# Re-placing ScalarE's work in the loading pass of a stream-mixing kernel

**Trace summary.** One profiled execution on the slowest core, in us unless ns is written; L12 is line 12 of the kernel. 1 busy time (PEld: TensorE's weight loads), 2 busy tenths in 40 slices (PEclk: granted clock), 3 DMA queues, 4 the chain that ended last, 5 costly groups with the idle time before them and its releaser, 6 DMA issues. The chain is left out here.

```text
span 3872.0 us, 100478 instructions
## 1 busy us (share of the span) xinstructions
PE 3520.9 (91%) x33384; PEld 2542.0 (66%) x33384; DVE 3356.5 (87%) x5333; ACT 2675.0 (69%) x5398; POOL 2668.5 (69%) x2449
## 2 busy tenths in 40 slices
PE   7868748899999999999999999999999999888685
PEld 6423134477778878787787778778777777763231
DVE  7789343299999999999999999999999999787890
ACT  5665457567767877777777777777777777567554
POOL 0012200199999999999999999999999999700111
PEclk9989879899999999999999999999999999999897
DMA  9549898622123112212212211311221111295498
GB/s 305 195 147 313 250 330 299 181 64 64 42 47 75 43 42 70 53 40 69 59 40 56 68 47 32 82 53 40 60 64 42 42 37 39 70 318 187 157 296 231
DMA packets 397753, 450.14 MB, mean 116 GB/s; under 512 B 83341, under 2 KB 215053, under 8 KB 396941
## 3 DMA queue, kind: packets, MB, share of 16 engines
q1 hardware_dynamic: 310686, 372.04, 32.7%
q10 hardware_dynamic: 86576, 71.84, 5.7%
HBM read 291.24 MB, written 152.57 MB: 115 GB/s over the span
## 5 line engine op out<-in xcount | busy, mean ns | idle before, releaser
L1687 POOL TENSOR_TENSOR scan_ch<-scan_hs,scan_c_bc 128x512 f32<-128x512 f32 x2048 | 2529.6, 1281 | 194.7 <-DMA scan_c_bc<-projected 120.4
L1648 DVE TENSOR_TENSOR_SCAN scan_hs<-scan_decay,scan_h_last,scan_bx 128x512 f32<-128x512 f32 x2048 | 2439.3, 1258 | 27.4 <-PE scan_bx L1730 25.2
L1511 ACT ACTIVATE scan_decay<-scan_neg_dt,scan_a_pos 128x512 f32<-128x512 f32 x2048 | 1405.7, 711 | 0.2 <-DVE scan_hs L1648 0.2
L1730 PE MATMUL scan_bx<-scan_b_diag,scan_u_time 64*128 64x128 f32 x16384 | 1197.6, 286 | 23.7 <-DVE scan_hs L1648 17.1
L1756 PE MATMUL scan_acc<-spare_spare,scan_ch 128*128 128x128 f32 x8192 | 1190.5, 282 | 13.2 <-POOL scan_ch L1687 9.0
L1730 PEld LDWEIGHTS scan_bx<-scan_b_diag,scan_u_time 64*128 64x128 f32 x16384 | 1001.9, 188 | 288.9 <-DVE scan_hs L1648 156.7
L1756 PEld LDWEIGHTS scan_acc<-spare_spare,scan_ch 128*128 128x128 f32 x8192 | 883.4, 141 | 256.0 <-POOL scan_ch L1687 90.0
L573 POOL TENSOR_TENSOR ffn_pre_blk<-ffn_const,ffn_ms_pre 128x128 f32<-128x128 f32 x64 | 28.0, 439 | 398.3 <-PE ffn_xp L706 260.8
L1481 ACT ACTIVATE scan_ln1p<-scan_work 128x512 f32<-128x512 f32 x128 | 76.7, 599 | 312.1 <-PE scan_work L1707 312.1
L722 PE MATMUL ffn_yp<-ffn_wb,ffn_y_slots 128*128 128x512 f32 x512 | 249.0, 632 | 8.9 <-ACT ffn_y_slots L894 8.9
L580 POOL TENSOR_TENSOR ffn_mix_blk<-ffn_const,ffn_ms 128x32 f32<-128x32 f32 x256 | 56.1, 250 | 224.8 <-PE ffn_op L757 131.4
(11 more groups left out here) (235 smaller groups left out, 3716.2 us busy)
## 6 DMA issues: line engine op xcount, KB each, us to landing
carried_rows<-x_dram SPq DMA_DIRECT2D x32, 1024.0 KB, 6.5
ffn_ring<-x_dram SPq DMA_DIRECT2D x32, 1024.0 KB, 5.9
carried_rows<-x SPq DMA_DIRECT2D x32, 1024.0 KB, 8.9
normed<-project_xT ACTq DMA_DIRECT2D x8, 4096.0 KB, 19.7
spare_spare<-normed SPq DMA_DIRECT2D x128, 256.0 KB, 2.8
scan_x_blk<-x SPq DMA_DIRECT2D x128, 256.0 KB, 2.8
x<-scan_o_sb ACTq DMA_DIRECT2D x128, 256.0 KB, 2.2
ffn_rows<-x SPq DMA_DIRECT2D x32, 1024.0 KB, 6.2
```

What stands on the lines that cost most here:

```text
L1511: A.activation(decay[:, n % RSLOTS, :], neg_dt[:, j % 2, :], ACT.Exp, scale=a_pos[:, j % DT, n:n + 1]).then_inc(s["decay"], 1)
L1648: V.tensor_tensor_scan(hs[:, n % HSLOTS, :], decay[:, n % RSLOTS, :], bx[n // 2 % 2][:, n % 2::2], h_last[:, j % DT, n:n + 1], ALU.mult, A ...
L1687: POOL.tensor_tensor(ch[:, n % GSLOTS, :], hs[:, n % HSLOTS, :], c_bc[:, par, n, :], ALU.mult).then_inc(s["scaled"], 1)
L1730: mm = PE.matmul(bx[p % 2][:, first:first + P], u_time[rows, j % 2, a, :], b_diag[rows, par, p, a, :, :].rearrange("p t e -> p (t e)"), st ...
```

**Timings so far.**

| what | before |
|---|---|
| time, median of 3 runs | 3871.27 us (3859.86 to 3875.84) |
| profiled execution: its own time, its span | 3873.82 us, 3872.0 us |
| granted TensorE clock, mean | 0.955 |
| PE, DVE, ACT, POOL busy | 3520.9, 3356.5, 2675.0, 2668.5 us |
| L853 row sums, L867 row squares in the first 480 us (48 each) | 28.1 us, 32.5 us |
| VectorE idle ahead of L1046, until the logarithm, whole run | 49.0 us in 20 waits |

**Reference program.**

```
x = x + 0.5 * ffn(layernorm(x))      # stage ffn1
x = x + attn(layernorm(x))           # projection and a state scan, untouched by the change
x = x + 0.5 * ffn(layernorm(x))      # stage ffn2

def ffn(x):                          # 4096 tokens, 4 streams of 512
    logits = x * rsqrt(mean(x * x) + eps) @ W.T + base   # 16 residual, 4 pre, 4 post per token
    H_res = sinkhorn_log(res)        # 50 iterations on a 4x4 matrix per token
    H_pre, H_post = softmax(pre), softmax(post)
    y = einsum(x, H_pre) @ W_branch
    return mix(x, H_res) + y * H_post
```

**Patch.** The first half's softmax starts after pair 8 in place of pair 9, and its logits are finished there, ahead of the next pair. ScalarE's six softmax functions no longer stand in one block: the two evictions of the next pair stand between them. VectorE takes 8 early row tiles in place of 16, so ScalarE takes sums and squares of 56 in place of 48. Of these, 24 sums stand in the loading pass, four behind each pair from pair 10 on, with their discarded full-size output in an SBUF tile (`y_slots`) in place of PSUM; the other 88 operations are spread over the 16 steps of `make_y(0)`, where 96 stood. The logarithm and exponential of block 0 are served after pair 13 in place of 14, those of blocks 1 to 4 after steps 0, 4, 8 and 12 in place of 1, 6, 10 and 14.

```diff
-EARLY = 16
+EARLY = 8
 SUMMED = RH - EARLY
-FIRST_PAIRS = 10
-PER_STEP = 6
-FIRST_PLACES = {1: 1, 6: 2, 10: 3, 14: 4}
+FIRST_PAIRS = GH // 2 + 1
+PAIR_SUMS = 4
+FIRST_PLACES = {0: 1, 4: 2, 8: 3, 12: 4}
...
-                if c >= 2:
+                if c >= 2 and c != FIRST_PAIRS:
                     add_parts(c - 2)
                 if c == FIRST_PAIRS - 1:
                     values_to_tokens(0)
-                if c == FIRST_PAIRS + 1:
+                    add_parts(c - 1)
+                if c == FIRST_PAIRS + 2:
                     pre_to_rows(0)
...
-            def softmax_functions(half):
...
+            def weights_exp(half):
+                act.wait_ge(s["ask"], half * ASKS + 1)
+                A.activation(hp[:, :, :], hp[:, :, :], ACT.Exp).then_inc(s["given"], 1)
+
+            def sums_log(half, k):
+                act.wait_ge(s["ask"], half * ASKS + 2 + 2 * k)
+                A.activation(tmp[:, :, :], z[:, :, :], ACT.Exp).then_inc(s["given"], 1)
+                act.wait_ge(s["ask"], half * ASKS + 3 + 2 * k)
+                A.activation(sm[:, :, :], sm[:, :, :], ACT.Ln).then_inc(s["given"], 1)
+
+            def matrix_exp(half):
+                act.wait_ge(s["ask"], half * ASKS + 6)
+                A.activation(pr[:, :, :], z[:, :, :], ACT.Exp).then_inc(s["given"], 1)
...
-                    if r >= EARLY + len(junk):
-                        act.wait_ge(s["sums"], r - EARLY - len(junk) + 1)
-                    A.activation(junk[r % len(junk)][:, :], xh[:, r, :], ACT.Identity,
+                    places = [y_slots[:, k, :] for k in range(2)] if r < EARLY + paired else [t[:, :] for t in junk]
+                    if r >= EARLY + len(places):
+                        act.wait_ge(s["sums"], r - EARLY - len(places) + 1)
+                    A.activation(places[r % len(places)], xh[:, r, :], ACT.Identity,
                                  accum_out=m.row_sum[:, r - EARLY:r - EARLY + 1]).then_inc(s["sums"], 1)
...
-                        statistics(n * PER_STEP, (n + 1) * PER_STEP)
+                        statistics(*(paired + k * (2 * SUMMED - paired) // GH for k in (n, n + 1)))
...
             pairs = HALVES * GH // 2
+            paired = (pairs - FIRST_PAIRS - 1) * PAIR_SUMS
...
-            softmax_functions(0)
-            for c in range(FIRST_PAIRS, pairs):
+            logits_of_pair(FIRST_PAIRS - 1, 0)
+            logits_in(FIRST_PAIRS - 2)
+            weights_exp(0)
+            transposed(FIRST_PAIRS, FIRST_PAIRS % 2, 0)
+            sums_log(0, 0)
+            transposed(FIRST_PAIRS, FIRST_PAIRS % 2, 1)
+            part_in(FIRST_PAIRS - 1)
+            sums_log(0, 1)
+            matrix_exp(0)
+            for c in range(FIRST_PAIRS + 1, pairs):
                 logits_of_pair(c, c % 2)
-                if c == pairs - 2:
+                if c > FIRST_PAIRS:
+                    statistics((c - FIRST_PAIRS - 1) * PAIR_SUMS, (c - FIRST_PAIRS) * PAIR_SUMS)
+                if c == pairs - 3:
                     absorb_functions(0, 0)
...
             token_rows(V, dve, stat, m, s, 0)
-            early_rows(2, 4)
             dve.wait_ge(s["bn"], RH + EARLY)
```

More of the change, by code:

```diff
@@ L943, in _ @@
             make_y(0)
-            softmax_functions(1)
+            weights_exp(1)
+            sums_log(1, 0)
+            sums_log(1, 1)
+            matrix_exp(1)
             make_y(1)
```

**Forecast.** The prediction took ScalarE's squares, the later of two chains ending each ffn stage's first half, as the bound. Squares about 3.5 us later a stage, 7 us in all, less some TensorE lead, gave 3875 us, range 3857 to 3890.

**Outcome.** The edit hardly moved the run time (+0.45%).

| | before | after |
|---|---|---|
| time, median of 6 runs each | 3870.18 us | 3890.64 us (3883.67 to 3895.12) |
| ratio after to before | | 1.0045, 95% interval 1.0031 to 1.006 |
| span of the profiled execution | 3872.0 us | 3887.6 us |

The kernel became about 0.45% slower: the time moved the way that the prediction's sum pointed, by some 17 us (by the ratio) to 20 us (by the medians) where the sum had 4 to 7. The median lies 0.6 us above the upper end of the predicted range, 3890 us; by the ratio it would be 3889 us, just inside.

What follows compares the result with a forecast made beforehand.

Steps and rivals of the forecast that it cites:

- the prediction's sum: Both ffn stages: squares end about 3.5 us later in each, 7 us in all, less some TensorE lead.
- ScalarE's squares end later than VectorE's blocks: End of the first half: VectorE waits 3.1 us for ScalarE's squares, so the later chain, ScalarE's, counts.
- much of VectorE's wait for the logarithm would stay: VectorE after its softmax: softmax starts about 4.8 us sooner, but much of the 7.46 us wait stays.
- a pair at 7.9 us: ScalarE's pairs with four sums of 0.6 us behind the TensorE wait: estimated 7.9 us, before 5.95.
- 4.5 us of waits at the early places: Steps 4 and 8: block and functions need 26.4 us, four steps about 23.5; ScalarE waits some 4.5 us.
- about 4 us given back by eight fewer operations: First half's branch steps on ScalarE: eight fewer operations give back about 4 us.
- the start of the first branch step: After the loading pass: the last pair starts some 3.4 us later, and the first branch step with it.
- Five pairs that lose 9.5 us: Pairs from pair 10 on: at 7.9 us a pair, five lose about 9.5 us.
- ScalarE's lead at the first of these pairs: Pair 10: ScalarE enters it about 4 us sooner, having evicted one more pair inside the softmax.
- The forecast of hardly any change, within 0.5%: Whole kernel: chance of same 0.85, against faster 0.08 and slower 0.07.
- the likeliest time: Whole kernel: predicted 3875 us, range 3857 to 3890.
- slow rival: Each stage loses 10 us: sums delay pairs by full length, early places stall every block; chance of slower 0.07.

**Why the prediction was right in direction and too small in size.**

**Main cause.** The 24 row sums that moved into the loading pass stand behind ScalarE's wait for TensorE instead of inside it. Before, TensorE had no pause in such a pair and set its 5.95 us. Now it runs ahead until its transpose banks are full and then stands still for 1.80 us while ScalarE sums. So four sums of 2.45 us lengthen each pair to 8.04 us, and the first branch step starts 7.4 and 8.5 us later in the two stages. With the same sums placed ahead of the wait and all else of the change kept, a pair takes 6.64 us, the second half's weights start 5.9 us sooner in each stage, and the kernel is as fast as before (ratio 0.9991, interval 0.998 to 1.0002, where the change has 1.0045, 1.0031 to 1.006).

**Why nothing came back later.** The 24 sums left the branch steps, 14.7 us at 0.61 each, but the steps got 8 sums and 8 squares for the tiles that VectorE gave up, 10.5 us, and ScalarE waits 4 us for VectorE at the places after steps 4 and 8. From the first step to the end of the squares the stage took 107.3 and 108.4 us, before 109.2 and 106.3. So the tiles are a cost of their own, which the moved sums pay for only where they fill a wait. Each part alone shows its side. With the softmax and the tiles, and no sums in the loading pass, the kernel took 1.0028 of the time before; with the softmax and the sums, and VectorE's tiles left to it, 1.0023; with the softmax alone, 0.9994. The two costs don't add (1.0018 with both, at the old places), because the operations of the tiles fill the waits that the missing sums open: ScalarE's waits for VectorE's blocks were 5.2 us in each stage without the tiles, and 0.7 and 1.4 us with both, at the old places.

**What the prediction had right.** It said that ScalarE's squares end later than VectorE's blocks and set the second half, and VectorE still waits for them: 14.4 us, before 3.1. (That the wait grew is the work of the new places: with the old ones it is 3.1 us again.) It said that much of VectorE's wait for the logarithm would stay: the softmax began 6.1 us sooner in ffn1, and the wait for the first logarithm even grew, from 7.46 to 9.31 us. It put a pair at 7.9 us; 8.04 was measured. It had 4.5 us of waits at the early places and about 4 us given back by eight fewer operations; 4 us and 4.2 us were found, so the steps were worth nothing, as it said.

**The step that failed: the start of the first branch step, put at 3.4 us later and measured 7.4 and 8.5.** One fault is in the sum itself. Five pairs that lose 9.5 us and start 4 us sooner make 5.5 us, not 3.4, and with 5.5 the prediction would have come to 12 us in all, where it had 7. It doesn't say where the other 2.1 us come from. In the trace of before, two of the five pairs took 6.64 and 7.16 us and not 5.95, which would explain 1.9 of them. Two terms were also mis-sized.
- The five pairs were counted at 7.9 us each. They took 44.6 us together in ffn1 and 41.8 in ffn2, before 31.7 in both, so they lost 12.9 and 10.1 us. At block 0's functions ScalarE does four sums and two functions in a row, and TensorE pauses 3.37 us. In ffn1 its granted clock then fell to a mean of 0.63 for a stretch, and this pair took 12.43 us; in ffn2 the pause was as long, the clock did not fall, and the pair took 9.61 us. The stages of the kernels with sums behind the pairs show this pair at 11.1 to 12.4 us five times in six.
- ScalarE's lead at the first of these pairs was counted as about 4 us in both stages, and was 5.6 us in ffn1 and 1.6 in ffn2. It follows the softmax, whose last exponential came at 71.2 and 74.8 us, before 76.6 and 74.4; in ffn2 VectorE's statistics of the first half had ended 2.7 us later than before. Over all kernels traced it came at 72.4 us on average in the eight stages with eight tiles on VectorE, and at 76.0 in the six with sixteen.

The forecast of hardly any change, within 0.5%, held only narrowly, by the ratio; the likeliest time was some 15 us low. The result lies nearer to the prediction's slow rival, 3892 us. That rival's first condition nearly held (2.09 of the 2.45 us of sums were paid in each pair), its second only in part (two of the four places waited).

**What stays open.** By the traces the change puts the second half 5.7 and 9.9 us later, 15.6 us in all, which is the whole difference of the two spans. Between the change and its version with the sums moved, the traces give 11.8 us and the runs about 20; the execution of that version that was profiled was the slowest of its ten, 3880.03 us where their median is 3870.99, which is about the gap. What the new places cost is not settled: undoing them alone brought 1.0018 against 1.0045 by the runs, but only 0.9 us a stage in the traces, and there too the profiled execution was the slowest of ten. What decides whether TensorE's clock falls behind the long pause is not shown either.

**What to carry to other kernels.**

- Work that is to fill an engine's wait has to stand ahead of the waiting instruction in that engine's order. One place behind it, the same work can cost nearly its full length, and where each of two engines waits for the other it stops that one as well. Here 2.45 us of sums cost 2.09 us a pair behind the wait and 0.69 ahead of it. Look at the wait's row before and after: 1.39 us became 1.22 and not 0.
- Before work is moved to an engine with idle time, ask which of the two chains ends last where they meet. Here VectorE waited 3 us for ScalarE there already, and the change gave ScalarE 16 more operations, 10.5 us a stage; with the softmax and these tiles alone the kernel took 1.0028 of the time before.
- When two parts of a change are each slower alone, undoing one of them tells little; look for what sets the period, and move only that.

**What the runs showed of the hardware.**

In ffn1 a pause of TensorE of 3.37 us was followed by a stretch with a mean granted clock of 0.63, between its two levels of 1.2 and 2.4 GHz: eight transposes took 1.94 us instead of 1.07, and the logit matmuls 3.15 instead of 1.93. The Trainium skill, "TensorE: Matmul & The Clock Gate", section "What's actually happening", says that the engine's default state is throttled and that activity releases the throttle; the fall in ffn1 agrees with that.

The length of the pause alone does not tell whether the clock falls. In ffn2 of the same execution a pause of 3.37 us was followed by a granted clock of 1.00. In the kernel with the sums moved, the transposes behind a pause of 2.03 us took 1.06 us; yet 13 us later the logit matmuls behind a pause of only 1.77 us took 3.49 instead of 1.93 us. TensorE's timeline in ffn1 of that kernel:

```profile
130.36 3.49 PE L644 MATMUL ffn_op<-ffn_ring,ffn_y_slots 128*32 128x256 f32 x32 [1.77 <-ACT spare_spare L816]
```

A row sum took 586 ns with its discarded output in PSUM and 628 ns with it in SBUF (ScalarE's groups in the first 480 us, after, shapes apart), but both start every 0.61 us:

```profile
L860 ACT ACTIVATE ffn_op<-carried_rows 128x512 f32<-128x512 f32 x32 | 18.8, 586 | 0.0
L860 ACT ACTIVATE ffn_y_slots<-carried_rows 128x512 f32<-128x512 f32 x24 | 14.8, 628 | 0.0
```

In the kernel with the sums moved the same sums to SBUF took 730 ns on average, still one every 0.61 us, so the duration does not go by the destination alone. The Trainium skill, "ScalarE: Activation LUTs", section "Step-by-step: what each stage is for", calls PSUM the lower-latency destination for ScalarE; the durations agree, and the rate doesn't show it.
